# Attention scores in two-part float32r operands, score and maximum products in two 64-row tiles, maxima over two banks, outputs in halves

## The chip, the cores and the metric

One core of a Trainium2 chip runs the whole program. The metric is the device time of the program in microseconds (us). The time before the change is 1278.76 us, the median of 3 runs (1278.35 to 1281.34).

## The reference, cut to what matters

The program is a Hyena layer followed by an attention and mixture-of-experts layer on one sequence of 2048 tokens with 128 channels. The change lies in the attention:

```python
h = _layer_norm(x, ln1_g, ln1_b)
q = ((x @ wq + bq) * HEAD_DIM ** (-0.5)).reshape(b, s, N_HEADS, HEAD_DIM)   # 16 heads of 8
k = (x @ wk + bk).reshape(b, s, N_HEADS, HEAD_DIM)
v = (x @ wv + bv).reshape(b, s, N_HEADS, HEAD_DIM)
scores = jnp.einsum('bqhd,bkhd->bhqk', q, k)       # 2048 x 2048 for each head
p = jax.nn.softmax(scores, axis=-1)
o = jnp.einsum('bhqk,bkhd->bqhd', p, v).reshape(b, s, d)
return o @ wo + bo
```

## The kernel before, in words

Five stages run one after the other: `hyena` (0 to about 198 us of the span), `attention_operands` (198 to 238), `attention` (238 to 1033), `attention_output` and `experts` (to 1276). The change touches `ScoreOperands`, `attention_operands`, `attention` and the scratch tensors in DRAM.

**Operands.** `attention_operands` projects q and k in four column chunks of 512 tokens each (L947, float32 matmuls), and splits each into three bfloat16 parts, so that sums of products of parts reach float32 accuracy. ScalarE writes the first and second part (L874, L864), VectorE the remainders (L912), GpSimd the third part (L847). SyncE stores each finished chunk of 128 x 3 x 512 bfloat16 to DRAM (L837). The values of v stay in SBUF (L926). The next stage begins when all stores have landed.

**Attention.** Work goes in steps. A step is one head and one tile of 128 positions, so there are 16 x 16 = 256 steps. For each step three things are computed:

- Maxima (`max_scores`, L1246): scores of 128 queries against 2048 keys, as four matmuls of 96 rows x 512 columns into a ring of three PSUM banks `ps_m`. VectorE takes each bank's row maximum (L1202). After 16 steps the head's maxima are negated (L1210), split into parts by GpSimd (L1128 to L1134), transposed on TensorE (`turn_neg`, L1261), copied by ScalarE (L1168) and put as extra rows into the q operand by a DMA (L1070).
- Scores (`scores`, L1235): the transposed scores, 128 keys against 2048 queries, with the negated maximum added through the extra rows. They are four matmuls of 512 columns into `ps_s`, two units of two banks. ScalarE takes the exponential of each unit of 1024 columns into `prob` (L1161).
- Outputs (`outputs`, L1263): v against `prob`, four float32 matmuls of 512 columns into the four 32-column tiles of the array (L1271), accumulated in one bank `ps_o` over the 16 steps of a head. The profile shows each float32 matmul as two records. A ones column in v gives the sums. At the end of a head ScalarE copies `ps_o` out (L1173).

The maxima run `AHEAD` = 19 steps ahead of the scores, so the stage begins with 20 steps of maxima alone (L1276). Then a hardware loop of 5 passes with 48 steps each (L1282) issues, for each step, in the order written out by hand: maximum 0, scores of unit 0 (two matmuls), maximum 1, scores of unit 1, maxima 2 and 3, outputs of the step before. The last 15 steps have no maxima (L1300). TensorE carries out its matmuls in this order, and a wait of one holds all behind it. The waits are: a maximum matmul needs the ring's bank read by VectorE; scores need their unit read by ScalarE; outputs need the step's exponentials.

SyncE loads the operands of a head (`load`, L1056): four DMAs with a broadcast in the source, 288 KB for q and three times 96 KB for k. The loads of three heads stand first in SyncE's queue in this stage, the expert weights and the small tables behind them. Later heads are loaded inside the loop, three heads ahead.

## Time and profile before

| | before |
|---|---|
| median of 3 runs | 1278.76 us |
| span of the profiled execution, first to last instruction | 1275.9 us |
| TensorE busy | 1154.1 us (90%) |
| VectorE busy | 1032.4 us (81%) |
| ScalarE busy | 788.8 us (62%) |
| GpSimd busy | 131.3 us (10%) |
| mean granted TensorE clock | 0.942 of full |
| 400 to 900 us: TensorE / VectorE / ScalarE busy | 485.39 / 438.94 / 336.79 of 500 us |

For the profiled execution only its span is given; its own time as a run is not listed apart, so the 2.9 us between span and median stand for what lies around the span. A busy share counts an engine from the first to the last record that covers it. Matmul records overlap, because a matmul's fill and drain are part of its record: the distance of two starts, not the length of a record, is what a matmul costs in a row of matmuls.

### The profile page before, as it was taken

How to read it: one execution, taken by the hardware profiler on the slowest of the kernel's cores; microseconds unless marked ns; L12 is line 12 of the kernel's file. 1: busy time of each engine (PE TensorE's matmuls, PEld its weight loads, DVE VectorE, ACT ScalarE, POOL GpSimd, SP SyncE). 2: the span in 40 equal slices, each digit the busy share in tenths (PEclk: the TensorE clock that was granted, in tenths of full speed). 3: DMA queues.
4: the chain of work that ended last, by engine and by line, in shares of the span. 5: the costliest groups of instructions: out<-in, count | busy, mean ns of one | idle time of the engine just before them, and what ended most of it. 6: DMA issues, size and time to landing. Idle time of an engine off the chain costs nothing. (4 is left out here: it accounts for less than half of the span.)

```text
span 1275.9 us, 20261 instructions
## 1 busy us (share of the span) xinstructions
PE 1154.1 (90%) x6116; PEld 538.1 (42%) x6190; DVE 1032.4 (81%) x1712; ACT 788.8 (62%) x1006; POOL 131.3 (10%) x212
## 2 busy tenths in 40 slices
PE   5799993499999999998999999999999968999994
PEld 2588882112333233332333233323333235777773
DVE  5876668598999799997999799988999577677677
ACT  4652522205766666765766666766766846898874
POOL 1400004711000000000000000000000006221110
PEclk9989996658999999998999999999999988999998
DMA  5140300500000000000000000000000201322001
GB/s 138 69 129 8 69 1 9 175 20 1 23 2 22 24 1 22 22 6 19 22 1 22 24 2 21 22 17 8 22 3 1 66 7 34 118 74 74 33 33 34
DMA packets 25328, 44.66 MB, mean 35 GB/s; under 512 B 5908, under 2 KB 19412, under 8 KB 23280
## 3 DMA queue, kind: packets, MB, share of 16 engines
q1 hardware_dynamic: 21965, 42.11, 11.0%
q10 hardware_dynamic: 3228, 1.18, 0.5%
q8 instruction: 64, 1.05, 0.3%
q14 instruction: 39, 0.32, 0.1%
q0 software_dynamic: 32, 0.00, 0.0%
HBM read 33.40 MB, written 5.37 MB: 30 GB/s over the span
## 5 line engine op out<-in xcount | busy, mean ns | idle before, releaser
L1202 DVE TENSOR_REDUCE at_maxes<-ps_m 128x1 f32<-128x512 f32 x1040 | 668.2, 687 | 93.0 <-PE ps_m L1254 90.9
L1161 ACT ACTIVATE at_prob<-ps_s 128x1024 f32<-128x1024 f32 x512 | 496.5, 1021 | 222.1 <-PE ps_s L1242 210.2
L1254 PE MATMUL ps_m<-so_k,so_q 96*128 96x512 bf16 x1040 | 377.5, 401 | 30.9 <-DMA so_k<-scr_k 18.1
L1242 PE MATMUL ps_s<-so_q,so_k 128*128 128x512 bf16 x950 | 290.8, 382 | 4.4 <-issue 0.5
L1271 PE MATMUL ps_o<-at_prob,so_v 128*32 128x512 f32 x2048 | 275.7, 608 | 0.6 <-ACT at_prob L1161 0.6
L1254 PEld LDWEIGHTS ps_m<-so_k,so_q 96*128 96x128 bf16 x1040 | 101.0, 97 | 347.3 <-DVE at_maxes L1202 223.9
L1242 PEld LDWEIGHTS ps_s<-so_q,so_k 128*128 128x128 bf16 x1024 | 98.5, 99 | 106.2 <-ACT at_prob L1161 19.8
L1632 ACT ACTIVATE ex_hid<-ps_h,ex_b_e 128x512 f32<-128x512 f32 x128 | 90.5, 707 | 31.7 <-PE ps_h L1810 29.2
L1633 ACT ACTIVATE ex_hid_hi<-ps_h,ex_b_e 128x512 fp32r<-128x512 f32 x128 | 91.1, 711 | 0.0
L1271 PEld LDWEIGHTS ps_o<-at_prob,so_v 128*32 128x32 f32 x2048 | 40.6, 108 | 111.1 <-issue 109.1
L1594 DVE TENSOR_TENSOR ex_hid_lo<-ex_hid,ex_hid_hi 128x512 fp32r<-128x512 f32 x112 | 84.2, 793 | 0.0
L1128 POOL TENSOR_TENSOR so_neg_parts<-at_neg,at_zeros 128x16 bf16<-128x16 f32 x16 | 3.5, 222 | 571.1 <-DVE at_neg L1210 571.1
L1810 PE MATMUL ps_h<-h_T_hi,ew_w_hi 128*128 128x512 f32 x128 | 51.9, 405 | 2.0 <-PEq L1321 1.9
L1737 DVE TENSOR_TENSOR ex_y_gated<-ps_y,ex_gate_b 128x512 f32<-128x512 f32 x28 | 19.3, 691 | 41.4 <-PE ps_y L1836 41.4
L1833 PE MATMUL ps_y<-ex_hid_hi,ew_w_hi 128*128 128x512 f32 x128 | 50.9, 398 | 0.0
L1810 PE MATMUL ps_h<-h_T_lo,ew_w_hi 128*128 128x512 f32 x128 | 50.8, 397 | 0.0
L1810 PE MATMUL ps_h<-h_T_hi,ew_w_lo 128*128 128x512 f32 x128 | 50.7, 396 | 0.0
L446 ACT ACTIVATE hy_buf_b<-hy_ps 128x512 f32<-128x512 f32 x24 | 18.1, 752 | 52.4 <-PE hy_ps L690 34.0
L1833 PE MATMUL ps_y<-ex_hid_hi,ew_w_lo 128*128 128x512 f32 x128 | 50.0, 391 | 0.0
L482 DVE COPY hy_buf_b<-hy_ps 128x512 f32<-128x512 f32 x24 | 19.3, 806 | 27.2 <-PE hy_ps L690 15.6
L1836 PE MATMUL ps_y<-ex_hid_lo,ew_w_hi 128*128 128x512 f32 x128 | 37.8, 403 | 2.1 <-DVE ex_hid_lo L1594 1.6
L446 ACT ACTIVATE hy_buf_a<-hy_ps 128x512 f32<-128x512 f32 x26 | 22.9, 882 | 24.6 <-PE hy_ps L620 13.7
(271 smaller groups left out, 1054.4 us busy)
## 6 DMA issues: line engine op xcount, KB each, us to landing
ex_gate_b<-scr_gate SPq DMA_DIRECT2D x8, 1024.0 KB, 4.7
so_q<-scr_q SPq DMA_DIRECT2D x16, 288.0 KB
so_k<-scr_k SPq DMA_DIRECT2D x48, 96.0 KB
ew_w<-in_L_ffn_w_dram SPq DMA_DIRECT2D x16, 256.0 KB, 3.5
hy_m_fwd<-in_c_fwd_dram SPq DMA_DIRECT2D x1, 2112.0 KB, 8.0
hy_m_inv_i<-in_c_inv_dram SPq DMA_DIRECT2D x1, 2112.0 KB, 8.6
hy_spec_re<-hy_spec_re SPq DMA_DIRECT2D x2, 1056.0 KB, 7.1
hy_spec_im<-hy_spec_im SPq DMA_DIRECT2D x2, 1056.0 KB, 11.7
```

The lines of the kernel that those rows point to most:

```text
L446: act.activation(dst, src, ACT.Copy).then_inc(act_taken, 1)
L1161: act.activation(prob[n % 3][:, 2 * BANK * half:2 * BANK * (half + 1)], ps_s[:, half, :], ACT.Exp)\
L1202: dve.tensor_reduce(maxes[:, n % NT, c:c + 1], ps_m[:, (n * CHUNK + c) % 3, :], AX.X, ALU.max)\
L1242: ins = pe.matmul(ps_s[:, half, BANK * c:BANK * (c + 1)], k_op[b][:, P * k:P * (k + 1)], q_op[b][:, at:at + BANK], start=True, stop=True)
L1254: pe.matmul(ps_m[:, (n * CHUNK + c) % 3, :], q_op[b][0:MROW, P * i:P * (i + 1)], k_op[b][0:MROW, BANK * c:BANK * (c + 1)], start=True, sto ...
L1271: ins = pe.matmul(ps_o[32 * j:32 * j + 32, :], v_op[b][:, k, :], prob[n % 3][:, BANK * j:BANK * (j + 1)], start=(k == 0), stop=(k == NT - 1))
L1594: return eng.tensor_tensor(hid_lo[n % 2][f][:, :], hid[n % 2][f][:, :], hid_hi[n % 2][f][:, :].bitcast(F32), ALU.subtract)
L1632: act.activation(hid[n % 2][f][:, :], ps_h[:, f, :], ACT.Relu, bias=b1_e[b][:, f:f + 1])
L1633: act.activation(hid_hi[n % 2][f][:, :], ps_h[:, f, :], ACT.Relu, bias=b1_e[b][:, f:f + 1])\
L1810: ins = pe.matmul(dst, lhs, rhs, start=(i == 0), stop=(i == len(terms) - 1))
L1833: pe.matmul(dst, w[p][:, f, :], hid_hi[n % 2][f][:, :], start=(f == 0 and p == "hi"), stop=False)
L1836: ins = pe.matmul(dst, w["hi"][:, f, :], hid_lo[n % 2][f][:, :], start=False, stop=(f == FT - 1))
```

## The change

q and k are kept in two float32r parts instead of three bfloat16 parts (`PARTS` = 2). ScalarE writes the first part straight from PSUM with the bias, VectorE the second part as the rest; the factor of q is put into the weights before. The operands have 2 x 2 x 8 = 32 rows, and are loaded twice, to rows 0 to 31 for the scores (with two rows of the negated maximum behind) and to rows 64 to 95 for the maxima (with one row of zeros behind), so that score matmuls lie in the array's rows 0 to 63 and maximum matmuls in its rows 64 to 127. `ps_m` becomes two units of two banks, one maximum each; `ps_s` three units of one bank, one exponential each. TensorE's order in a step becomes: score 0, maximum 0, score 1, maximum 1, score 2, maximum 2, outputs of the left half of the columns, maximum 3, score 3, outputs of the right half. The maxima run 20 steps ahead instead of 19. The diff, cut to its core:

```diff
+            act.wait_ge(scaled_ready, 1)
+                act.wait_ge(pe_unit, u.number(f"{name}{n}") + 1)
+                act.activation(part[name][:, 0, cols(n)], bank(f"{name}{n}"), ACT.Identity, bias=bias[name][:, 0:1])\
+                   .then_inc(hi_ready, 1)
...
+            dve.tensor_scalar(w["q"][:, :], w["q"][:, :], HD ** -0.5, None, ALU.mult)
+            dve.tensor_scalar(bias["q"][:, :], bias["q"][:, :], HD ** -0.5, None, ALU.mult).then_inc(scaled_ready, 1)
+            dve.wait_ge(scaled_ready, 1)
...
+            for m, (n, name) in enumerate(names):
+                dve.wait_ge(hi_ready, m + 1)
+                dve.scalar_tensor_tensor(out=part[name][:, 1, cols(n)], in0=bank(f"{name}{n}"),
+                                         scalar=bias[name][:, 0:1], in1=part[name][:, 0, cols(n)].bitcast(F32),
+                                         op0=ALU.add, op1=ALU.subtract).then_inc(lo_ready, 1)
...
-PARTS = 3
+PARTS = 2
 ROWS = PARTS * PARTS * HD
-MROW = 96
-assert ROWS <= MROW
+MAX_AT = 64
+assert ROWS == 32
 G = 3
-AHEAD = NT + 3
+AHEAD = NT + 4
...
-        ps_s = ctx.enter_context(nc.psum_tensor("ps_s", [P, 2, 2 * BANK], F32))
-        ps_m = ctx.enter_context(nc.psum_tensor("ps_m", [P, 3, BANK], F32))
+        ps_s = ctx.enter_context(nc.psum_tensor("ps_s", [P, 3, BANK], F32))
+        ps_m = ctx.enter_context(nc.psum_tensor("ps_m", [P, 2, 2 * BANK], F32))
...
-        N_LOAD = 4
-        TURN = 13
-
-
-        FREE_SCORE, FREE_MAX, FREE_PROB = 2, 3, 3
+        N_LOAD = 6
+        TURN = 12
+        TURN_AT = CHUNK - 1
+
+
+        FREE_SCORE, FREE_MAX, FREE_PROB = 3, 2, 3
+
+        def score_bank(n, c):
+            return ps_s[:, (n * CHUNK + c) % 3, :]
...
-                q = scr["q"][bass.ds(h, 1)].rearrange("o e a t -> (o e a) t")
-                sp.dma_start(q_op[b][0:ROWS, :],
-                             q.rearrange("(o r) t -> o r t", o=1).to_broadcast([PARTS, PARTS * HD, L]))\
-                  .then_inc(op_loaded[b], 16)
-                for c in range(PARTS):
-                    k = scr["k"][bass.ds(h, 1), :, c:c + 1].rearrange("o e c t -> (o e) c t")
-                    sp.dma_start(k_op[b][PARTS * HD * c:PARTS * HD * (c + 1), :],
-                                 k.to_broadcast([HD, PARTS, L]))\
+                k = scr["k"][bass.ds(h, 1)].rearrange("o e c t -> (o e c) t")
+                for base in (0, MAX_AT):
+                    sp.dma_start(k_op[b][base:base + ROWS, :].bitcast(F32),
+                                 k.rearrange("(o r) t -> o r t", o=1).to_broadcast([PARTS, PARTS * HD, L]))\
                       .then_inc(op_loaded[b], 16)
+                    for a in range(PARTS):
+                        q = scr["q"][bass.ds(h, 1), :, a:a + 1].rearrange("o e a t -> (o e) a t")
+                        at = base + PARTS * HD * a
+                        sp.dma_start(q_op[b][at:at + PARTS * HD, :].bitcast(F32), q.to_broadcast([HD, PARTS, L]))\
+                          .then_inc(op_loaded[b], 16)
 
             def neg_rows(h, b):
                 sp.wait_ge(neg_T_ready, h + 1)
-                sp.dma_start(q_op[b][MROW:MROW + PARTS, :], neg_T[:, :]).then_inc(row_loaded, 16)
+                sp.dma_start(q_op[b][ROWS:ROWS + PARTS, :].bitcast(F32), neg_T[:, :].bitcast(F32)).then_inc(row_loaded, 16)
...
+            def exps(s, n, units=range(CHUNK)):
+
+                for c in units:
+                    act.wait_ge(score_ready, s * CHUNK + (c + 1))
+                    if c == 0:
                         act.wait_ge(pv_done, s + 1)
-                    act.activation(prob[n % 3][:, 2 * BANK * half:2 * BANK * (half + 1)], ps_s[:, half, :], ACT.Exp)\
+                    act.activation(prob[n % 3][:, BANK * c:BANK * (c + 1)], score_bank(n, c), ACT.Exp)\
...
+                        exps(it * body + (q + 1), q + 1, range(0, 2))
+                        take_neg(it * G + (q // NT + 1), q + 1)
+                        exps(it * body + (q + 1), q + 1, range(2, CHUNK))
+                    else:
+                        exps(it * body + (q + 1), q + 1)
...
+                for half in range(2):
+                    dve.wait_ge(max_mm, t * 2 + (half + 1))
+                    dve.tensor_reduce(maxes[:, n % NT, half:half + 1], ps_m[:, half, :], AX.X, ALU.max)\
...
-            def scores(s, n, halves=range(2)):
+            def score(s, n, c):
 
                 b, k = n // NT % G, n % NT
-                for half in halves:
-                    pe.wait_ge(exp_done, s * 2 + (half + 1))
-                    for c in range(2):
-                        at = BANK * (2 * half + c)
-                        ins = pe.matmul(ps_s[:, half, BANK * c:BANK * (c + 1)], k_op[b][:, P * k:P * (k + 1)],
-                                        q_op[b][:, at:at + BANK], start=True, stop=True)
-                    ins.then_inc(score_ready, 1)
-
-            def max_scores(t, n, it, banks=range(CHUNK)):
+                pe.wait_ge(exp_done, s * CHUNK + (c + 1))
+                pe.matmul(score_bank(n, c), k_op[b][0:ROWS + PARTS, P * k:P * (k + 1)],
+                          q_op[b][0:ROWS + PARTS, BANK * c:BANK * (c + 1)], start=True, stop=True)\
+                  .then_inc(score_ready, 1)
+
+            def max_score(t, n, it, c):
 
 
                 b, i = n // NT % G, n % NT
-                if i == 0 and banks[0] == 0:
+                if i == 0 and c == 0:
                     pe.wait_ge(op_loaded[b], (it + n // NT // G + 1) * (16 * N_LOAD))
-                for c in banks:
-                    pe.wait_ge(max_done, t * CHUNK + (c + 1))
-                    pe.matmul(ps_m[:, (n * CHUNK + c) % 3, :], q_op[b][0:MROW, P * i:P * (i + 1)],
-                              k_op[b][0:MROW, BANK * c:BANK * (c + 1)], start=True, stop=True).then_inc(max_mm, 1)
-
-            def turn_neg(h, s):
+                if c % 2 == 0:
+                    pe.wait_ge(max_done, t * 2 + (c // 2 + 1))
+                rows = slice(MAX_AT, MAX_AT + ROWS + 1)
+                ins = pe.matmul(ps_m[:, c // 2, BANK * (c % 2):BANK * (c % 2 + 1)], q_op[b][rows, P * i:P * (i + 1)],
+                                k_op[b][rows, BANK * c:BANK * (c + 1)], start=True, stop=True)
+                if c % 2 == 1:
+                    ins.then_inc(max_mm, 1)
+
+            def turn_neg(h, s, n, c=TURN_AT):
 
                 pe.wait_ge(neg_ready, h + 1)
-                pe.wait_ge(exp_done, s * 2 + 2)
-                pe.transpose(ps_t[:, 0:P], neg_parts[:, :], ident_b[:, :]).then_inc(neg_turned, 1)
-
-            def outputs(s, n, h):
+                pe.wait_ge(exp_done, s * CHUNK + (c + 1))
+                pe.matmul(score_bank(n, c)[:, 0:P], neg_parts[:, :], ident_r[:, :], start=True, stop=True)\
+                  .then_inc(neg_turned, 1)
+
+            def outputs(s, n, h, half):
 
                 b, k = n // NT % G, n % NT
-                if k == 0:
-                    pe.wait_ge(v_ready, h + 1)
-                    pe.wait_ge(o_taken, h + 1)
-                pe.wait_ge(exp_done, s * 2 + (FREE_SCORE + 2))
+                if half == 0:
+                    if k == 0:
+                        pe.wait_ge(v_ready, h + 1)
+                        pe.wait_ge(o_taken, h + 1)
+                    pe.wait_ge(exp_done, s * CHUNK + (FREE_SCORE + CHUNK))
+                w = BANK // 2
                 for j in range(CHUNK):
-                    ins = pe.matmul(ps_o[32 * j:32 * j + 32, :], v_op[b][:, k, :],
-                                    prob[n % 3][:, BANK * j:BANK * (j + 1)], start=(k == 0), stop=(k == NT - 1))
-                ins.then_inc(pv_done, 1)
+                    ins = pe.matmul(ps_o[32 * j:32 * j + 32, w * half:w * (half + 1)], v_op[b][:, k, :],
+                                    prob[n % 3][:, BANK * j + w * half:BANK * j + w * (half + 1)],
+                                    start=(k == 0 and half == 0), stop=(k == NT - 1), skip_group_check=True)
+                if half == 1:
+                    ins.then_inc(pv_done, 1)
 
             pe.nop().then_inc(pv_done, FREE_PROB)
             for t in range(AHEAD + 1):
-                max_scores(t, t, 0)
+                for c in range(CHUNK):
+                    max_score(t, t, 0, c)
                 if t == NT + 1:
-                    turn_neg(0, 0)
+                    turn_neg(0, 0, 0, 0)
+            pe.wait_ge(neg_T_ready, 1)
             pe.wait_ge(row_loaded, 16)
-            scores(0, 0)
+            for c in range(CHUNK):
+                score(0, 0, c)
             with pe.Fori(0, loops) as it:
                 for q in range(body):
                     n = q + 1
+                    s = it * body + n
                     if n % NT == 0:
                         pe.wait_ge(row_loaded, it * (16 * G) + (n // NT + 1) * 16)
 
                     m = n + AHEAD
-                    turned = q % NT == TURN
-                    if turned:
-                        turn_neg(it * G + (q // NT + 1), it * body + n)
-                    max_scores(it * body + m, m, it, [0])
-                    scores(it * body + n, n, [0])
-                    max_scores(it * body + m, m, it, [1])
-                    if turned:
+                    t = it * body + m
+                    for c in range(CHUNK - 1):
+                        score(s, n, c)
+                        max_score(t, m, it, c)
+                    if q % NT == TURN:
+                        turn_neg(it * G + (q // NT + 1), s, n)
+                    outputs(it * body + q, q, it * G + q // NT, 0)
+                    max_score(t, m, it, CHUNK - 1)
+                    if q % NT == TURN:
                         pe.wait_ge(neg_T_ready, it * G + (q // NT + 2))
-                    scores(it * body + n, n, [1])
-                    max_scores(it * body + m, m, it, [2, 3])
-                    outputs(it * body + q, q, it * G + q // NT)
+                    score(s, n, CHUNK - 1)
+                    outputs(it * body + q, q, it * G + q // NT, 1)
             for s in range(loops * body + 1, N_STEP):
-                scores(s, s)
-                outputs(s - 1, s - 1, NH - 1)
-            outputs(N_STEP - 1, N_STEP - 1, NH - 1)
+                for c in range(CHUNK - 1):
+                    score(s, s, c)
+                outputs(s - 1, s - 1, NH - 1, 0)
+                score(s, s, CHUNK - 1)
+                outputs(s - 1, s - 1, NH - 1, 1)
+            for half in range(2):
+                outputs(N_STEP - 1, N_STEP - 1, NH - 1, half)
```

## Rows read from the trace of the kernel before

**Rows 1.** The page, costliest groups: operation, shapes, count | busy, mean ns | idle before it.
```profile
L1202 DVE TENSOR_REDUCE at_maxes<-ps_m 128x1 f32<-128x512 f32 x1040 | 668.2, 687 | 93.0 <-PE ps_m L1254 90.9
L1271 PE MATMUL ps_o<-at_prob,so_v 128*32 128x512 f32 x2048 | 275.7, 608 | 0.6 <-ACT at_prob L1161 0.6
```
**Rows 2.** Timeline of one loop step: start us, us, engine, line, operation, count [idle before].
```profile
602.99 1.06 PE L1271 MATMUL ps_o<-at_prob,so_v 128*32 128x512 f32 x8
603.98 0.10 PEld L1254 LDWEIGHTS ps_m<-so_k,so_q 96*128 96x128 bf16 x1 [0.84 <-DVE at_maxes L1202]
604.22 0.60 PE L1242 MATMUL ps_s<-so_q,so_k 128*128 128x512 bf16 x2
604.42 2.59 DVE L1202 TENSOR_REDUCE at_maxes<-ps_m 128x1 f32<-128x512 f32 x4 [0.25 <-PE ps_m L1254]
605.30 0.59 PE L1254 MATMUL ps_m<-so_k,so_q 96*128 96x512 bf16 x2
605.83 1.06 PE L1271 MATMUL ps_o<-at_prob,so_v 128*32 128x512 f32 x8
```
**Rows 3.** Timeline of the steps of maxima alone.
```profile
246.73 38.54 PE L1254 MATMUL ps_m<-so_k,so_q 96*128 96x512 bf16 x65 [18.08 <-DMA so_k<-scr_k]
247.38 37.76 DVE L1202 TENSOR_REDUCE at_maxes<-ps_m 128x1 f32<-128x512 f32 x63 [13.42 <-PE ps_m L1254]
...
286.02 9.65 DVE L1202 TENSOR_REDUCE at_maxes<-ps_m 128x1 f32<-128x512 f32 x16
286.77 0.10 PEld L1254 LDWEIGHTS ps_m<-so_k,so_q 96*128 96x128 bf16 x1 [0.87 <-DVE at_maxes L1202]
```
**Rows 4.** Timeline of float32r matmuls in the experts, the first after a pause.
```profile
1097.44 0.19 PEld L1810 LDWEIGHTS ps_h<-h_T_hi,ew_w_hi 128*128 128x128 f32 x1
1097.45 0.50 PE L1810 MATMUL ps_h<-h_T_hi,ew_w_hi 128*128 128x512 f32 x1
1097.79 0.40 PE L1810 MATMUL ps_h<-h_T_lo,ew_w_hi 128*128 128x512 f32 x1
...
1098.95 0.39 PE L1810 MATMUL ps_h<-h_T_hi,ew_w_hi 128*128 128x512 f32 x1
```
**Rows 5.** Timeline of ScalarE and VectorE after the loop.
```profile
999.20 2.28 DVE L1226 TENSOR_TENSOR z<-z,ho_bo 128x2048 f32<-128x2048 f32 x1
999.23 0.60 ACT L1173 ACTIVATE at_o_out<-ps_o 128x512 f32<-128x512 f32 x1
...
1003.91 3.90 ACT L1161 ACTIVATE at_prob<-ps_s 128x1024 f32<-128x1024 f32 x4 [0.27 <-PE ps_s L1242]
...
1008.08 3.90 ACT L1161 ACTIVATE at_prob<-ps_s 128x1024 f32<-128x1024 f32 x4 [0.27 <-PE ps_s L1242]
```
**Rows 6.** Timeline at the start of a loop pass, and around a transposed maximum.
```profile
436.08 0.10 PEld L1254 LDWEIGHTS ps_m<-so_k,so_q 96*128 96x128 bf16 x1 [3.39 <-issue]
...
989.40 1.07 PE L1271 MATMUL ps_o<-at_prob,so_v 128*32 128x512 f32 x8
...
992.43 1.06 PE L1271 MATMUL ps_o<-at_prob,so_v 128*32 128x512 f32 x8
```
**Rows 7.** Windows, TensorE alone: from:to, us, busy (records), granted clock, DMA share, GB/s.
```profile
62.00:66.00 4.00, 3.14 (x15) 0.51 0.00 0
114.00:118.00 4.00, 3.33 (x30) 1.00 0.00 0
```
**Rows 8.** Windows: us, busy (records) of PE, PEld, DVE, ACT, POOL, clock, DMA share, GB/s.
```profile
235.00:236.00 1.00, 0.00 (x0) 0.00 (x0) 0.00 (x0) 0.00 (x0) 0.00 (x0) 0.50 1.09 382
242.00:243.00 1.00, 0.00 (x0) 0.00 (x0) 0.00 (x0) 0.00 (x0) 0.81 (x3) 0.50 0.41 131
260.00:270.00 10.00, 10.00 (x18) 1.76 (x17) 10.00 (x18) 2.30 (x4) 0.00 (x0) 0.50 0.04 11
```
**Rows 9.** Timeline of SyncE's queue: first store of parts, first load of operands.
```profile
224.18 0.64 SPq L837 DMA_DIRECT2D scr_q<-op_part_q  x1
...
238.48 0.93 SPq L1059 DMA_DIRECT2D so_q<-scr_q  x1
```

113 lines of the change are left out of this document (31 added, 82 removed).

## The prediction

> **What bounds the kernel now.** I read the page's costliest groups first: the maxima keep VectorE 668 us and each takes 687 ns [rows 1], so VectorE, with four of them per step, is close to the limit. Then the timeline of one loop step, to see who waits for whom [rows 2]. Outputs start at 602.99 and again at 605.83, so a step is 2.84 us, and TensorE has no gap in it: eight bfloat16 matmuls from 603.98 on (0.22 us each from start to start, 1.32 us for the six up to 605.30), 0.10 us between the last of them and the outputs, and the outputs, 602.99 to 603.98, 0.99 us. VectorE is idle 0.25 of a step and waits for TensorE. TensorE bounds the loop, VectorE would at some 2.6. The loop's 240 steps are 681 us of the 1275.9 us span. The rest of the stage: 20 steps of maxima alone, where a reduction follows another every 0.598 us (37.76 us for 63) [rows 3], bounded by VectorE; and 15 steps without maxima, bounded by ScalarE: 4.17 us for two, 1003.91 to 1008.08 [rows 5].
>
> The sum is a difference against the profiled execution. Its span is 1275.9 us, the median 1278.76; the 2.9 us around the span stay, so I add the difference to the median.
>
> **The loop step after the change, if the tiles run side by side.** Prices first. A float32r matmul of 512 columns costs 0.23 us from start to start (1097.79 to 1098.95, five matmuls), nearly as a bfloat16 one [rows 4]. But the first after a pause costs more: its weight load starts at 1097.44 and the next matmul at 1097.79, 0.35 us, so 0.11 to 0.12 us of weight load lie bare; I take 0.11. Of the outputs' 0.99 us, 2048 columns at 2.4 GHz are 0.85; 0.14 is filling and emptying. Half the columns take 0.43 less, so half outputs cost 0.99 - 0.43 = 0.56. A reduction over 1024 columns is not in the trace. VectorE took 2.28 us for 2048 columns in SBUF [rows 5] and 0.687 for 512 in PSUM, a slope of 1.04 ns a column, so 1.22 us; the bounds are 1.20 and 1.29 (two of now, end to start).
>
> TensorE alone: after the outputs the weights of score 0 and maximum 0 lie bare (0.22), two more pairs start behind (0.46), the third pair's columns 0.23, 0.10 to change to the outputs, outputs 0.56, again 0.22, 0.23 and 0.10, outputs 0.56: 2.68 us.
>
> VectorE alone: two reductions, about 2 x 1.13 = 2.26 us. ScalarE: a unit of 512 columns takes 0.60 us, as the copy at 999.23 does [rows 5], four at most 2.4. Both are shorter, so I look for a loop through the waits. Maximum 2 may not start before the reduction of the second half of the step before has ended, since that half has only one buffer; and between maximum 2 and maximum 3 stand the first half of the outputs and two changes of tile shape, while VectorE can begin only when maximum 3 is done. The loop is:
>
> - from the end of a reduction to the released weight load, 0.06 (a reduction from 286.02 ends at 286.71, the load starts at 286.77) [rows 3];
> - bare weights 0.11, maximum 2's columns 0.23, change 0.10;
> - half outputs 0.56;
> - bare weights of maximum 3, 0.11, and from its start to VectorE's start 0.43 (0.44 from the weight load at 603.98 to 604.42, with 0.01 of bare load in it) [rows 2];
> - the reduction, 1.22.
>
> Sum 2.82 us. It is longer than TensorE's 2.68, so TensorE waits ahead of maximum 2, and behind it score 3 and both outputs wait, and ScalarE for score 3. So the step falls by only 0.02 us, 5 us in 240 steps: the time saved on TensorE becomes a wait for VectorE. Bounds of the step: without bare weights and changes 2.82 - 0.42 = 2.40; with tiles one after the other 3.38 (below).
>
> The trace of before has no two matmuls in different row tiles. Nearest are the outputs: four column tiles at once, eight records in 1.06 us where one has 608 ns [rows 1, 2]. I take it that row tiles do the same. The bare 0.10 and the 0.14 belong to changes between the full array and 32-column tiles; I take them for the change from 64-row tiles too, and there are four in a step instead of two.
>
> The Trainium skill, "TensorEngine Tiling (Array Packing)", Key Properties, says that a change of tiling mode, not of tile, drains the engine. The 0.10 and 0.14 [rows 2] agree; with a free change the sum would be 2.62.
>
> **The other parts.**
>
> - Operands stage. One ScalarE and one VectorE operation per chunk replace five operations on three engines, so GpSimd leaves and the first store comes, by my estimate, 3 us earlier than 224.18 [rows 9]. The stores grow from 8 x 384 KB to 8 x 512 KB, 4.2 MB. At 350 GB/s, between the mean of before and the 382 GB/s seen [rows 8], that is 12 us, plus some 2 us to start and land: the next stage begins at about 235 instead of 238.48 [rows 9]. -3.5 us; bounds -6 and +1. The scaling of the weights (a 128 x 128 operation on VectorE, ahead of h's evacuation) is in it with 0.3 us.
> - First load. Maxima start 8.25 us after the first load's issue, 238.48 to 246.73 [rows 3, 9], behind 576 KB. The load becomes 1024 KB in six DMAs instead of four. At the 131 GB/s seen then [rows 8] 448 KB more are 3.4 us, two issues more some 1.5: +5 us; bounds 0 and +12. Later loads have some 45 us a head and stay hidden; SyncE's queue holds the row of negated maxima only behind loads issued a turn earlier. The expert weights behind the first loads come later, but ScalarE needs them only before the first transposed maximum, some 40 us on.
> - Maxima alone. The granted clock is 0.50 there, the 1.2 GHz level [rows 8], where 512 columns are 0.43 us. The loop of one half: 0.06 + 0.11 + 0.43, then 0.65 from the second matmul's start to VectorE (246.73 to 247.38 [rows 3]), 1.22: 2.47 a step. 21 steps are 51.9 us against 20 x 2.39 = 47.8. +4; bounds 0 (VectorE back to back, 21 x 2.26) and +6.
> - Transposed maxima. A step with one is 3.03 us now, 989.40 to 992.43, 0.19 over the others [rows 6]. After, the transpose stands between maximum 2 and maximum 3, in the binding loop, as a full-array matmul with a change and bare weights of its own, and waits for the step's first exponential: some 0.4. The 15 turns cost +3 us; bounds 0 and +8. The negation and two instead of four GpSimd operations lie in VectorE's slack.
> - The last 15 steps. TensorE: 0.11 + 0.69 + 0.10 + 0.56 + 0.11 + 0.23 + 0.10 + 0.56 = 2.46, over ScalarE's, against 4.17 / 2 = 2.085 now [rows 5]. +5.5 us; bounds -1 and +7.
> - Starts of loop passes: TensorE stands up to 3.39 us at the branch [rows 6], four times. I leave it; a pass has 16 instead of 8 output records a step, so more to fetch: 0 to +5, taken as 0.
>
> The Trainium skill, "DMA: Bandwidth & Descriptors", on why a DMA increments its semaphore by 16, says that a DMA is spread over the largest number of engines up to 16 that divides the slowest dimension of both sides. By it the loads of k would go over two engines only, and my estimate of the first load would be +8 instead of +5.
>
> Sum: -5 - 3.5 + 5 + 4 + 3 + 5.5 = +9. Forecast 1278.8 + 9 = 1288 us.
>
> **Rivals.**
>
> 1. Faster: the bare weights vanish because weights of one row tile load while the other works, also across a wait, and the changes of mode shorten. For it: a 64-row tile is a shorter way through the array, and weight loads run ahead in the trace [rows 4]. Against: the weight load is what waits for VectorE in the rows (0.87 us of idle before L1254 at 286.77 [rows 3]). The step would be 2.82 - 0.22 = 2.60: 53 us less in the loop; with half of the extra cost in the other parts, 1278.8 - 57 + 7 = 1229 us. It is on the faster side from a step below 2.78 on.
> 2. Slower: row tiles overlap only in part. From a pair of 0.23 to one of 0.31, TensorE's own 2.68 becomes 3.00 and binds: +43 us, 1331 us. TensorE takes over above 0.265 a pair. For it: no row shows two row tiles. The Trainium skill, "TensorE: Matmul & The Clock Gate", Part 3, has four row tiles of 32 rows at 3.07 times the speed of one; by that share my estimate for two is 0.30 a pair.
> 3. Slower: no overlap of the tiles. Eight matmuls at 0.23, bare weights 0.22, two times 0.66: 3.38 us a step, 0.54 more: +130 us and the rest, 1418 us.
> 4. Slower: the clock. TensorE now waits in each step. At 0.50 its own loop is 4.34 us (pairs 0.43, outputs 0.99). The clock was 0.51 at 62 to 66 us with few matmuls before, and 0.50 all through the maxima alone, but 1.00 at 114 to 118 with 3.33 of 4 us busy [rows 7, 8]. With a third of the time low the step is 3.33: 1410 us.
>
> **How the numbers follow.** The forecast 45% (its own range 1270 to 1305), rival 1 20% (1215 to 1265), rival 2 12% (1305 to 1345), rivals 3 and 4 9% each, anything else 5%. The range takes in most of the first three: 1225 to 1345. About 0.3%, 4 us, is what a measurement can tell here. Faster by more: rival 1, a third of the forecast's case and a little of the rest, 0.38; within: 0.12; slower: 0.50.
>
> **What would show it.** The timeline of a step after: period near 2.82; a weight load of L1254's successor that waits for VectorE once a step, and two reductions of 1.22 us with some 0.4 us idle before the second of them; score and maximum records that start 0.1 us apart. A wait of TensorE for nothing and VectorE idle longer speaks for rivals 2 or 3; a granted clock under 0.9 in the loop for rival 4; reductions that follow each other at once, or a period of 2.6, for rival 1. The stage's start, its first reduction and the last 15 steps show the other terms one by one. The forecast is wrong if the step leaves 2.75 to 2.9.

## The result: 1681.67 us, 31.5% slower, with TensorE's clock at its lower level through the whole attention

The changed kernel takes 1681.67 us (median of 4 runs, 1680.95 to 1683.53) against 1278.67 us for the kernel before in the same comparison; the ratio is 1.315, with an interval from 1.3131 to 1.3168. The forecast was 1288 us with a range up to 1345. It was wrong, by 394 us.

The page of the profile after, with the rows that answer to [rows 1]: operation, shapes, count | busy, mean ns | idle before it. PEclk is the granted clock in 40 slices of the span, in tenths.

```profile
PEclk9999865555555555555555555555555555799998
L1176 DVE TENSOR_REDUCE at_maxes<-ps_m 128x1 f32<-128x1024 f32 x522 | 637.1, 1224 | 497.9 <-PE ps_m L1226 497.8
L1131 ACT ACTIVATE at_prob<-ps_s 128x512 f32<-128x512 f32 x1024 | 556.8, 597 | 553.6 <-PE ps_s L1213 531.7
L1226 PE MATMUL ps_m<-so_k,so_q 33*128 33x512 f32 x1044 | 633.4, 708 | 28.9 <-DMA so_q<-scr_q 24.7
L1248 PE MATMUL ps_o<-at_prob,so_v 128*32 128x256 f32 x4096 | 554.8, 633 | 1.2 <-issue 1.2
```

The first line tells the result: from the seventh slice to the 34th, the end of the attention, the clock is a row of fives. The reduction is what it was priced at (1224 ns for 1.22 us), yet VectorE now idles 497.9 us ahead of it instead of 93.0, nearly always for a maximum product. ScalarE idles 553.6 us, most of it for scores. TensorE idles 28.9 us ahead of the maximum products, most of it for the first load, and 1.2 us ahead of the outputs: it hardly waits, it is slow.

One step in the timeline of TensorE, and the window of 500 us (busy us and records of PE, PEld, DVE, ACT, POOL, then granted clock, DMA share, GB/s). They answer to [rows 2, 8]:

```profile
601.28 1.08 PE L1248 MATMUL ps_o<-at_prob,so_v 128*32 128x256 f32 x8
602.29 0.79 PE L1226 MATMUL ps_m<-so_k,so_q 33*128 33x512 f32 x1
602.30 0.79 PE L1213 MATMUL ps_s<-so_q,so_k 34*128 34x512 f32 x1
...
604.62 0.62 PE L1213 MATMUL ps_s<-so_q,so_k 34*128 34x512 f32 x1
604.62 0.62 PE L1226 MATMUL ps_m<-so_k,so_q 33*128 33x512 f32 x1
605.05 0.62 PE L1226 MATMUL ps_m<-so_k,so_q 33*128 33x512 f32 x1
605.60 1.08 PE L1248 MATMUL ps_o<-at_prob,so_v 128*32 128x256 f32 x8
...
400.00:900.00 500.00, 494.96 (x2723) 175.46 (x2725) 278.23 (x234) 251.21 (x466) 5.12 (x21) 0.50 0.05 17
```

The queue of SyncE and the first maximum product of the changed kernel, which answer to [rows 9, 3]:

```profile
235.02 0.83 SPq L1033 DMA_DIRECT2D so_k<-scr_k  x1
...
254.06 2.07 PE L1226 MATMUL ps_m<-so_k,so_q 33*128 33x512 f32 x4 [24.74 <-DMA so_q<-scr_q]
```

Three things are to be seen in the step. A score and a maximum product that stand next to each other (a pair) start together, to 0.01 us, and the next pair follows 0.43 us later (604.62 to 605.05), which is 512 columns at 1.2 GHz for both: the two row tiles run side by side completely. The step is 4.32 us, 601.28 to 605.60. And the clock is 0.50, the 1.2 GHz level, while matmul records cover 495 of 500 us of TensorE.

Where the 403.3 us between the spans (1275.9 and 1679.2) went can be read from the starts of the groups. `ps_o` is copied out once a head; "copy" stands for that.

| stretch | before, us | after, us | difference |
|---|---|---|---|
| to the first maximum product | 246.73 | 254.06 | +7.33 |
| from there to the first outputs | 51.91 | 56.32 | +4.41 |
| to the first copy | 43.95 | 68.17 | +24.22 |
| from the first to the 15th copy | 656.64 | 989.84 | +333.20 |
| to the copy of the last head | 32.83 | 66.51 | +33.68 |

That is 402.8 us; what follows, the experts above all, costs the same as before. So 391 of the 403 us lie in the steps that have outputs.

### The profile page after: what moved, and what is told of

It is laid out like the page before. It is cut to its first block and busy times, and to the rows that moved or that the text cites. A ratio compares the mean times of both kernels' runs of the same rounds, so it can differ in the third digit from the quotient of the medians.

```text
span 1679.2 us, 24384 instructions
## 1 busy us (share of the span) xinstructions
PE 1551.8 (92%) x8242; PEld 729.8 (43%) x8242; DVE 998.6 (59%) x1192; ACT 841.3 (50%) x1506; POOL 116.0 (7%) x172
## 5 line engine op out<-in xcount | busy, mean ns | idle before, releaser
L1176 DVE TENSOR_REDUCE at_maxes<-ps_m 128x1 f32<-128x1024 f32 x522 | 637.1, 1224 | 497.9 <-PE ps_m L1226 497.8
L1131 ACT ACTIVATE at_prob<-ps_s 128x512 f32<-128x512 f32 x1024 | 556.8, 597 | 553.6 <-PE ps_s L1213 531.7
L1226 PE MATMUL ps_m<-so_k,so_q 33*128 33x512 f32 x1044 | 633.4, 708 | 28.9 <-DMA so_q<-scr_q 24.7
L1213 PE MATMUL ps_s<-so_q,so_k 34*128 34x512 f32 x1024 | 623.6, 708 | 9.4 <-issue 7.1
L1248 PE MATMUL ps_o<-at_prob,so_v 128*32 128x256 f32 x4096 | 554.8, 633 | 1.2 <-issue 1.2
L1213 PEld LDWEIGHTS ps_s<-so_q,so_k 34*128 34x128 f32 x1024 | 285.1, 308 | 254.9 <-ACT at_prob L1131 219.4
L1226 PEld LDWEIGHTS ps_m<-so_k,so_q 33*128 33x128 f32 x1044 | 287.1, 306 | 248.7 <-issue 194.0
L1248 PEld LDWEIGHTS ps_o<-at_prob,so_v 128*32 128x32 f32 x4096 | 103.2, 139 | 274.1 <-ACT at_prob L1131 150.0
L1102 POOL TENSOR_TENSOR so_neg_parts<-at_neg,at_zeros 128x16 fp32r<-128x16 f32 x16 | 3.5, 220 | 799.9 <-DVE at_neg L1184 799.9
L1798 PE MATMUL ps_h<-h_T_lo,ew_w_hi 128*128 128x512 f32 x128 | 51.1, 399 | 0.0
L482 DVE COPY hy_buf_b<-hy_ps 128x512 f32<-128x512 f32 x24 | 19.3, 806 | 25.9 <-PE hy_ps L690 15.5
```

The source lines that it names most:

```text
L1131: act.activation(prob[n % 3][:, BANK * c:BANK * (c + 1)], score_bank(n, c), ACT.Exp)\
L1176: dve.tensor_reduce(maxes[:, n % NT, half:half + 1], ps_m[:, half, :], AX.X, ALU.max)\
L1213: pe.matmul(score_bank(n, c), k_op[b][0:ROWS + PARTS, P * k:P * (k + 1)], q_op[b][0:ROWS + PARTS, BANK * c:BANK * (c + 1)], start=True, st ...
L1226: ins = pe.matmul(ps_m[:, c // 2, BANK * (c % 2):BANK * (c % 2 + 1)], q_op[b][rows, P * i:P * (i + 1)], k_op[b][rows, BANK * c:BANK * (c + ...
L1248: ins = pe.matmul(ps_o[32 * j:32 * j + 32, w * half:w * (half + 1)], v_op[b][:, k, :], prob[n % 3][:, BANK * j + w * half:BANK * j + w * ( ...
L1798: ins = pe.matmul(dst, lhs, rhs, start=(i == 0), stop=(i == len(terms) - 1))
```

## The experiments

### 1. Rows: the same products over 64 rows, the added ones zero

Rows 34 to 63 and 97 to 127 of both operands hold zeros; nothing else changes.

```diff
-                pe.matmul(score_bank(n, c), k_op[b][0:ROWS + PARTS, P * k:P * (k + 1)],
-                          q_op[b][0:ROWS + PARTS, BANK * c:BANK * (c + 1)], start=True, stop=True)\
+                pe.matmul(score_bank(n, c), k_op[b][0:64, P * k:P * (k + 1)],
+                          q_op[b][0:64, BANK * c:BANK * (c + 1)], start=True, stop=True)\
...
-                rows = slice(MAX_AT, MAX_AT + ROWS + 1)
+                rows = slice(MAX_AT, P)
```

> The changed kernel, with the score matmuls over all 64 rows of the upper tile and the maximum matmuls over all 64 of the lower (the added rows hold zeros, as do both operands there). Nothing else moves. Theory R (the granted clock stays at 0.50 because the matmuls of the loop use few of the array's rows, 34 and 33): clock 1.00 in the loop, step 2.82 us as the prediction's loop gives it, and 1681.7 - 240 x 1.50 - some 25 for the last steps = about 1297 us. Theory S (the clock stays where the loop finds it) and theory H (the halves and the pauses around them hold it down): no change, step 4.32, 1682 us.

Measured: 1303.54 us (1301.96 to 1305.11, 2 runs), 378 us less, with a mean clock of 0.926 instead of 0.621; theory R had forecast about 1297. Timeline of one step of this kernel, its window, and ScalarE's copies of finished outputs:

```profile
602.59 0.64 PE L1248 MATMUL ps_o<-at_prob,so_v 128*32 128x256 f32 x8
603.16 0.50 PE L1226 MATMUL ps_m<-so_k,so_q 64*128 64x512 f32 x1
603.16 0.50 PE L1213 MATMUL ps_s<-so_q,so_k 64*128 64x512 f32 x1
603.59 0.64 PE L1248 MATMUL ps_o<-at_prob,so_v 128*32 128x256 f32 x8
604.16 0.50 PE L1213 MATMUL ps_s<-so_q,so_k 64*128 64x512 f32 x1
604.50 0.39 PE L1213 MATMUL ps_s<-so_q,so_k 64*128 64x512 f32 x1
604.97 0.18 PEld L1226 LDWEIGHTS ps_m<-so_k,so_q 64*128 64x128 f32 x1 [0.29 <-DVE at_maxes L1176]
604.98 0.50 PE L1226 MATMUL ps_m<-so_k,so_q 64*128 64x512 f32 x1
605.40 0.64 PE L1248 MATMUL ps_o<-at_prob,so_v 128*32 128x256 f32 x8
...
400.00:900.00 500.00, 484.23 (x3997) 199.97 (x3994) 408.40 (x343) 367.32 (x686) 7.35 (x30) 0.96 0.09 26
...
542.84 0.60 ACT L1144 ACTIVATE at_o_out<-ps_o 128x512 f32<-128x512 f32 x1
588.02 0.60 ACT L1144 ACTIVATE at_o_out<-ps_o 128x512 f32<-128x512 f32 x1
641.18 0.60 ACT L1144 ACTIVATE at_o_out<-ps_o 128x512 f32<-128x512 f32 x1
```

The order, the number and the columns of the matmuls are those of the changed kernel; only the rows that they use differ, and they hold zeros. The clock goes from 0.50 to 0.96 and 378 of the 403 us go with it. So it is shown that the time was lost to the clock, and that in this order of the loop the rows in use decide its level. What it is about the rows that counts for the chip is not shown; experiments 2 and 7 tell more of it. The step is 2.81 us, where the prediction had 2.82. The copies are 45.18 us apart for a head of 16 steps, and 53.16 us where a pass of the loop begins in between.

### 2. Halves or whole, and a start with a full array

Two other reasons for the low clock: the shorter outputs and the greater number of tile changes, and the way the loop begins (from the low level of the maxima alone it might never climb). The first kernel issues the outputs in one piece again, the second issues 40 matmuls over the full array ahead of the first scores.

```diff
-                    outputs(it * body + q, q, it * G + q // NT, 0)
                     max_score(t, m, it, CHUNK - 1)
...
-                    outputs(it * body + q, q, it * G + q // NT, 1)
+                    outputs(it * body + q, q, it * G + q // NT)
```

> The changed kernel with the outputs of a step in one piece at its end, four matmuls of 512 columns as before the change, instead of two halves: two changes of tile shape fewer per step. Theory H (pauses): clock 1.00, TensorE's own loop 0.22 + 0.92 + 0.10 + 0.99 = 2.23 us, VectorE's 2.26 to 2.4, so a step near 2.4 and about 1200 us. Theories R and S: clock stays 0.50, step 0.22 + 4 x 0.43 + 0.10 + 1.86 = 3.9 us, about 1580 us.

```diff
+            for i in range(40):
+                pe.matmul(ps_o[:, :], ident_r[:, :], ew.w1_part[0]["hi"][:, 0:BANK], start=True, stop=True)
             for c in range(CHUNK):
                 score(0, 0, c)
```

> The changed kernel with 40 matmuls of 128 rows x 512 columns (float32r, real weights, result not used) ahead of the first scores, so that the loop begins at the high clock. They cost 10 to 17 us. Theory S: the clock is 1.00 from the burst to the end of the loop, step 2.82, about 1310 us. Theory R and H: the clock falls back to 0.50 within the first steps of the loop and the step is 4.32, about 1695 us.

Measured: 1648.70 us (1647.04 to 1650.37, 2 runs) and 1694.45 us (1694.15 to 1694.76, 2 runs), both at 0.50 from 400 to 900 us. Theory H fell: whole outputs save 33 us and leave the clock where it was. (Theory R's time for them, 1580, was 69 us short: a step is 4.15 us, from outputs at 599.41 to 603.56, and not 3.9.) Theory S, that the loop keeps the level that it finds, fell as well, by the second kernel. Windows of the kernel with the burst:

```profile
315.00:320.00 5.00, 5.00 (x23) 3.73 (x21) 0.00 (x0) 0.21 (x1) 0.00 (x0) 1.00 0.00 0
320.00:322.00 2.00, 1.78 (x8) 0.73 (x7) 0.01 (x1) 2.00 (x5) 0.00 (x0) 0.95 0.00 0
322.00:326.00 4.00, 4.00 (x22) 1.46 (x24) 2.44 (x2) 1.93 (x4) 0.00 (x0) 0.50 0.00 0
```

The burst did raise the clock to 1.00. It was lost again by 322, within the first step of pairs and after the first four scores, where TensorE was covered 1.78 of 2.00 us, and it stayed lost while TensorE was covered 4.00 of 4. To enter at the upper level is not enough. One entry doesn't show whether this loop could hold that level if it kept it over its first steps; experiment 7 has a loop with the same rows that could.

### 3. Without the row tiles

Maximum products over 96 rows and scores over all 128, from row 0, one after the other, with one copy of the operands; parts, halves and two-bank maxima as in the change.

```diff
-MAX_AT = 64
+MAX_AT = 0
+MROW = 96
...
-                for base in (0, MAX_AT):
+                for base in (0,):
```

> The changed kernel without row tiles: the 32 operand rows are loaded once, rows 32 to 95 and 98 to 127 are zeros, the negated maximum lies in rows 96 and 97, the maximum matmuls use 96 rows and the score matmuls 128, one after the other, as before the change. Still float32r, halves, two-bank maxima. Theory R: clock 1.00, step 8 x 0.23 + 0.22 + 2 x 0.66 = 3.38 us, about 1415 us. If float32r or the halves hold the clock down instead: 0.50, step 8 x 0.43 + 0.22 + 2 x 1.09 = 5.8 us, about 2050 us.

Measured: 1432.86 us (1431.61 to 1434.10, 2 runs), 18 us over theory R's 1415; clock 0.943, and 0.98 from 400 to 900 us. So float32r and the halves don't hold the clock down. Outputs start at 600.00 and 603.41: a step of 3.41 us, against 3.38 in the prediction's rival for tiles that don't overlap. So the tiles are worth 0.60 us a step (3.41 less 2.81) once the clock is kept, and cost 249 us (1681.67 less 1432.86) when it is not.

### 4. How many rows

Both tiles at 48 rows; and the kernel before with fewer rows, 72 for the maxima and 99 for the scores.

```diff
-                pe.matmul(score_bank(n, c), k_op[b][0:64, P * k:P * (k + 1)],
+                pe.matmul(score_bank(n, c), k_op[b][0:48, P * k:P * (k + 1)],
...
-                rows = slice(MAX_AT, P)
+                rows = slice(MAX_AT, MAX_AT + 48)
```

> As e1_rows64, but both tiles use 48 rows instead of 64 (rows 34 to 47 and 97 to 111 hold zeros). Theory R (rows in use decide, by degrees): either as with 64 rows, clock 0.96, about 1303 us, or as with 34, clock 0.50, 1682 us, or a mix of both levels between these; anything over 64 or under 34 rows' time would speak against it. Rival: what counts is that both tiles are filled to the last row; then 1682 us.

> The kernel before, whose maximum matmuls use 96 rows (24 of zeros) and whose score matmuls use 128 (53 of them zeros): here 72 and 99, only rows that carry numbers. Theory R: fewer rows lower the clock in this kernel too, if they are few enough; at 0.50 throughout a step would be 8 x 0.43 + 0.10 + 1.85 = 5.4 us instead of 2.84, about 1890 us; if 99 and 72 rows still suffice, no change, 1279 us. Rival P (only 64-row tiles have the effect): no change, 1279 us.

Measured: with 48 rows one run of 1312.68 us (mean clock 0.917) and one of 1402.28 (0.832), so the same program came out 90 us apart. The shorter one was profiled. It stood at 0.50 up to about 332 us and at the upper level afterwards, but for the starts of the loop's passes; the kernel with 64 rows rose at 311. Where the longer run lost its time is not shown, as it has no trace. The rival that both tiles must be filled to the last row (1682 us) fell.

```profile
306.00:350.00 44.00, 43.78 (x287) 17.13 (x286) 30.53 (x26) 27.49 (x51) 0.44 (x2) 0.70 0.01 1
350.00:450.00 100.00, 100.00 (x855) 41.70 (x855) 86.94 (x74) 78.26 (x147) 1.47 (x6) 1.00 0.08 25
```

The kernel before with 72 and 99 rows takes 1288.48 us (1283.66 to 1290.26, 5 runs), ratio 1.0063 with an interval from 1.0034 to 1.0091. Its clock is 0.98 from 400 to 900 us, and its copies lie 45.5 us apart as before. So 72 and 99 rows still suffice, as both theories allowed; this run does not tell them apart.

### 5. Whole outputs with 64 rows, and the first load

With the clock kept, are whole outputs better than halves? And the k loads: instead of one DMA whose source repeats (two copies of 16 rows), two plain DMAs of 16 rows each.

```diff
-                    sp.dma_start(k_op[b][base:base + ROWS, :].bitcast(F32),
-                                 k.rearrange("(o r) t -> o r t", o=1).to_broadcast([PARTS, PARTS * HD, L]))\
-                      .then_inc(op_loaded[b], 16)
+                    for a in range(PARTS):
+                        at = base + PARTS * HD * a
+                        sp.dma_start(k_op[b][at:at + PARTS * HD, :].bitcast(F32), k).then_inc(op_loaded[b], 16)
```

> The kernel of e1_rows64 (64 rows in both tiles) with the outputs of a step in one piece at its end. Theory W (at the high clock the step is set by the loop maximum 2 - half outputs - maximum 3 - reduction, 2.82 us): without outputs between maximum 2 and maximum 3 that loop is 0.06 + 0.11 + 0.23 + 0.23 + 0.43 + 1.22, some 2.1 us, and VectorE's two reductions (2.26) or TensorE's 0.22 + 0.92 + 0.10 + 0.99 = 2.23 us bind; a step near 2.35 us, 1303.5 - 240 x 0.46 = about 1195 us, and VectorE over 90% busy in the loop. Rival T (TensorE's own work of a step, 2.68 us with halves, and its low-clock spells set it): two changes fewer and one load of bare weights fewer give 0.3 us less, 2.5 us, about 1230 us.

> As e5_rows64_whole, but each load of k with a broadcast of two in its source becomes two plain DMAs of 16 rows. Theory D (the first load takes 18.9 us instead of 8.3 since the loads of k with the factor 2 in front are spread over few DMA engines): the first maximum comes 8 to 10 us earlier after the first load, and the time falls by as much. Rival: the 1024 KB themselves cost it (448 KB more at 131 GB/s are 3.4 us): then at most 1 us is gained, or two issues more cost 1 us.

Measured: whole outputs with 64 rows 1287.25 us (1284.93 to 1288.06, 5 runs), ratio 1.0066 with an interval from 1.0044 to 1.0087. That is better than halves by 16 us, but 57 to 92 us above both expectations, which had counted engines and not followed the scores' waits. Timeline of one step of this kernel:

```profile
600.58 0.50 PE L1213 MATMUL ps_s<-so_q,so_k 64*128 64x512 f32 x1
...
601.20 2.06 ACT L1131 ACTIVATE at_prob<-ps_s 128x512 f32<-128x512 f32 x4 [0.62 <-PE ps_s L1213]
601.38 2.36 DVE L1176 TENSOR_REDUCE at_maxes<-ps_m 128x1 f32<-128x1024 f32 x2 [0.33 <-PE ps_m L1226]
601.85 0.18 PEld L1213 LDWEIGHTS ps_s<-so_q,so_k 64*128 64x128 f32 x1 [0.44 <-ACT at_prob L1131]
602.27 1.06 PE L1246 MATMUL ps_o<-at_prob,so_v 128*32 128x512 f32 x8
603.27 0.49 PE L1213 MATMUL ps_s<-so_q,so_k 64*128 64x512 f32 x1
```

Score 3 waits for the bank that exponential 0 of the same step reads. The loop is: score 0 starts at 600.58, exponential 0 at 601.20 (0.62), its end and the weights of score 3 at 601.85 (0.65), outputs at 602.27 (0.42), the next score 0 at 603.27 (1.00): 2.69 us, which is the step. VectorE, idle 0.33 of it, is no longer the bound.

The split loads take 13.3 us off: 1273.98 us (1271.58 to 1276.33, 10 runs), ratio 0.9964 with an interval from 0.9951 to 0.9978, so this version is the first below the kernel before. Theory D had 8 to 10 us, all in the wait for the first load. That wait became 7.0 us shorter, 19.6 to 12.6 from issue to first maximum, and the first maximum itself comes 5.5 us earlier. Another 6.2 us are saved at the four starts of loop passes, where the copies lie 51.1 to 52.5 us apart with whole loads and 49.4 to 51.1 with split ones; how loads lengthen a pass's start no run takes apart. The wait for the first load, in the changed kernel and then with the split loads (windows, the last two columns are DMA share and GB/s):

```profile
242.00:254.00 12.00, 0.00 (x0) 0.00 (x0) 0.00 (x0) 0.00 (x0) 10.04 (x21) 0.50 0.29 89
```

```profile
242.00:248.00 6.00, 0.00 (x0) 0.00 (x0) 0.00 (x0) 0.00 (x0) 5.15 (x10) 0.50 0.81 135
248.29 2.07 PE L1226 MATMUL ps_m<-so_k,so_q 64*128 64x512 f32 x4 [18.28 <-DMA so_q<-scr_q]
```

With the repeating source the 16 DMA engines were busy 0.29 of the time, with plain sources 0.81. The first maximum comes at 248.29 instead of 253.81, where it came with whole outputs and repeating sources.

### 6. The order of the loop

Two orders, to take the score loop away. First, score 3 behind the outputs; then also the maximum ahead of the score in each pair.

```diff
+                    outputs(it * body + q, q, it * G + q // NT)
                     if q % NT == TURN:
                         pe.wait_ge(neg_T_ready, it * G + (q // NT + 2))
                     score(s, n, CHUNK - 1)
-                    outputs(it * body + q, q, it * G + q // NT)
```

> The kernel with 64 rows in each tile, outputs in one piece and the k loads split (1273.98 us), with one thing moved: score 3 of a step is issued after the outputs instead of ahead of them. Theory E (the 2.69 us of a step are a loop through score 3: score 0 done .62, exponential 0 .60, score 3 .05 + .42, outputs 1.00; score 3 waits for the bank of score 0 and the outputs and the next score 0 wait behind it): the loop is gone, exponential 0 is long done when score 3 comes. TensorE then has outputs 1.00, score 3 alone .3, three pairs and maximum 3 alone, about 2.5 us; VectorE's two reductions need 2.45. Step 2.52, about 246 steps x -0.17 = -42 us: 1232 us. Rival W (the step is held by the ring of max product, reduction, max product, whatever the scores do): step stays 2.69, 1274 us. Rival A (ScalarE gets exponential 3 late and becomes the limit: 4 x .60 and a gap of .2 to .3): step 2.65, 1264 us.

```diff
-                        score(s, n, c)
                         max_score(t, m, it, c)
+                        score(s, n, c)
```

> As the run before, and in each of the three pairs of a loop step the maximum product is issued ahead of the score, so that score 3 runs beside the next maximum 0, score 0 beside maximum 1, and so on: no product runs alone. Theory E with TensorE at its floor (four pairs .3 and outputs 1.00 = 2.2 us) leaves VectorE as the bound: two reductions of 1.22 = 2.44 and their hand-over: step 2.46, 1218 us. Rival P (the order inside a pair does nothing, since TensorE was no bound any more): as the run before, 1232 us. Rival X: maximum 0 at the head of the queue waits for the first reduction and holds the scores behind it, exponentials start late: step 2.65, 1264 us.

Measured: 1322.39 us for the first (1320.84 to 1326.71, 5 runs), ratio 1.0354 with an interval from 1.0331 to 1.0377. That is slower, and none of the three theories had it. The second: 1258.84 us (6 runs, five of them from 1255.52 to 1259.45, one of 1277.29 with a clock of 0.911 instead of 0.934), ratio 0.9831 with an interval from 0.9811 to 0.9852. Timelines of a step, of the first and of the second:

```profile
600.92 0.50 PE L1213 MATMUL ps_s<-so_q,so_k 64*128 64x512 f32 x1
601.45 2.06 ACT L1131 ACTIVATE at_prob<-ps_s 128x512 f32<-128x512 f32 x4 [2.65 <-PE ps_s L1213]
602.10 0.50 PE L1213 MATMUL ps_s<-so_q,so_k 64*128 64x512 f32 x1 [0.22 <-ACT at_prob L1131]
602.19 0.72 PE L1226 MATMUL ps_m<-so_k,so_q 64*128 64x512 f32 x2
602.84 1.06 PE L1246 MATMUL ps_o<-at_prob,so_v 128*32 128x512 f32 x8
603.84 0.50 PE L1213 MATMUL ps_s<-so_q,so_k 64*128 64x512 f32 x1
```

```profile
602.30 2.07 ACT L1131 ACTIVATE at_prob<-ps_s 128x512 f32<-128x512 f32 x4 [0.54 <-PE ps_s L1213]
...
602.95 0.50 PE L1213 MATMUL ps_s<-so_q,so_k 64*128 64x512 f32 x1
602.95 0.50 PE L1226 MATMUL ps_m<-so_k,so_q 64*128 64x512 f32 x1
603.38 1.07 PE L1246 MATMUL ps_o<-at_prob,so_v 128*32 128x512 f32 x8
604.38 0.50 PE L1213 MATMUL ps_s<-so_q,so_k 64*128 64x512 f32 x1
```

The three score banks make a new loop: score 3 to exponential 3 is 0.53, the exponential and the hand-over 0.65, then comes score 2 of the next step, which needs exponential 3's bank. In the first order maxima 2 and 3 run one after the other behind it, so outputs come 0.74 later, and 1.00 for the outputs closes the loop at 2.92 us. In the second, score 2 and maximum 3 are a pair: 0.43 instead of 0.74, and the step is 2.61. The order inside a pair, which rival P put at nothing, was worth 64 us. Theory E (1218 us) missed by 41, since it had no loop through the score banks. Rival X's 1264 us is near, but by luck: its mechanism was a maximum 0 that waits and holds the scores up, and in the trace maximum 0 starts together with score 3, at 604.38.

### 7. Which of the two products needs the rows

In the order of 1258.84 us, the maxima back to 33 rows; then the scores back to 34 as well.

```diff
-                rows = slice(MAX_AT, P)
+                rows = slice(MAX_AT, MAX_AT + ROWS + 1)
```

> As the run before, but the maximum products use 33 rows again and the scores 64: what the clock follows. Theory N (it follows the rows in use together: 64 + 33 is as little over the 34 + 33 of the changed kernel as 48 + 48, which had both levels): the clock at one level or the other by stretches, 1230 to 1420 us. Theory M (each product counts by itself, scores of 64 rows are enough to hold it up): clock .93, 1218 us as the run before. Theory L (the tile of fewer rows decides): 0.50 through the loop, step 4.1 us, about 1640 us.

> The kernel of 1256.15 us (scores 64 rows, maximum products 33 rows, maximum first, outputs whole, score 3 behind them) with the scores put back to 34 rows, nothing else. Theory M (the rows of the score products alone make the difference): 0.50 through the loop; low-clock step from the low-clock rows of the changed kernel, four pairs at .62 to .79 and outputs whole, about 4.0 us, 246 steps x 1.4 us more than at the high level: about 1610 us. Rival O (the order and the fuller TensorE now hold the clock up, and e11 owed its level to that): 1256 us. Rival B (both count): a mixture, 1300 to 1500 us.

Measured: scores 64 and maxima 33 rows take 1256.15 us (1255.49 to 1261.92, 4 runs), ratio 0.9837 with an interval from 0.9810 to 0.9863: as fast as with 64 rows in both and at a clock of 0.98, as theory M had it (its time, 1218 us, came from the order's expectation and missed with it). With 34 and 33 rows: 1414.39 and 1484.22 us in two runs. Windows of the kernel with 64 and 33 rows, then windows and TensorE's timeline of the run of 1484.22:

```profile
400.00:900.00 500.00, 468.48 (x2871) 184.02 (x2873) 423.60 (x369) 377.87 (x737) 8.05 (x33) 0.98 0.12 27
```

```profile
400.00:690.00 290.00, 287.99 (x1113) 94.23 (x1109) 164.22 (x145) 147.40 (x286) 3.38 (x14) 0.50 0.08 17
700.00:900.00 200.00, 187.65 (x1130) 73.48 (x1128) 166.19 (x145) 148.80 (x290) 3.23 (x13) 0.95 0.14 30
...
712.00:716.00 4.00, 3.81 (x28) 1.57 (x28) 3.25 (x3) 3.23 (x7) 0.00 (x0) 0.97 0.03 6
976.00:980.00 4.00, 4.00 (x14) 0.80 (x10) 2.36 (x2) 1.57 (x3) 0.00 (x0) 0.50 0.26 74
...
706.30 0.79 PE L1226 MATMUL ps_m<-so_k,so_q 33*128 33x512 f32 x1 [1.88 <-issue]
975.08 0.79 PE L1226 MATMUL ps_m<-so_k,so_q 33*128 33x512 f32 x1 [3.35 <-issue]
```

The same 145 reductions take 290 us at 0.50 and 200 us at 0.95, in one execution of one loop. The last two kernels differ only in the rows of the score products, and 30 rows of zeros there are worth at least 158 us (1414.39 less 1256.15). That is the cleanest view of what the rows do.

The trace shows a second thing. In this run the level changes only in the first steps of a pass of the loop. It rose at 712 us, about 5 us behind TensorE's stand of 1.88 us, held the upper level through two passes but for some 7 us at the start of the second, near 840, and fell at 975, at the end of the stand of 3.35 us. So a loop with these rows can hold either level, for a whole pass of 48 steps. With 64 rows in the scores the clock falls at the starts of passes too (experiments 1 and 7), but it was back at the upper level within some 10 us each time. Here it came to the upper level in two passes of five.

That the scores' rows alone decide (theory M, 1610 us) fell, and so did the rival that the order alone does (1256 us). Theory B, that both count, had the time (1300 to 1500 us). But the order of this run and its split loads come together against experiment 2, which had the same rows and whole outputs and stood at 0.50 throughout; TensorE's step at the lower level is nearly the same in both, 4.14 us a step here (66.19 us a head of 16) and 4.21 there (67.4). Which part of the difference lets the clock rise, or whether chance has a share in it, two runs don't show.

## Why the prediction was wrong, point by point

**The step that failed** is the level of the clock in the loop. The forecast's sum took every term of the step at the upper level, and left the lower one to rival 4, with a chance of 9% and a third of the time low, 1410 us. The full price stood there: "At 0.50 its own loop is 4.34 us"; the trace has 4.32. Times 240 steps, the 1.50 us over 2.84 are 360 us; measured are 24.2 + 333.2 = 357 us, and 33.7 more in the last steps, which the prediction hadn't priced at that level. What failed is how it was weighed. The clock was judged by whether TensorE has matmuls to do: 3.33 of 4 us busy gave 1.00 and few matmuls 0.51 [rows 7]. By that the change looked harmless, and it is not: TensorE was covered 494.96 of 500 us at 0.50. What the change took away was rows, 96 and 128 of them down to 33 and 34, and that was in the diff and weighed nowhere. One row of before did speak: the maxima alone, covered 10.00 of 10 us by records of matmuls with 96 rows and yet at 0.50 [rows 8]. (18 matmuls at 0.43 us are 7.7 us of columns, so covered is not the same as dense.) The prediction used it as a price and named it in rival 4, but drew nothing from it for the loop. Rival 4's reason, that TensorE waits in each step, was the wrong one as well: the kernel of experiment 1 has the same waits and 0.96.

**The other terms can be read in experiment 1**, which is the changed kernel with the clock kept. It is 1303.54 us, 15.5 over the forecast.

- Loop step 2.82: measured 2.81. The wait of the third maximum's weights for VectorE is there (0.29 us at 604.97), reductions take 1.22, and the saving of TensorE did turn into a wait. Forecast were -5 us for the loop's steps and +3 for the transposed maxima. The copies lie 45.17 us apart where they lay 45.54, over 14 heads -5.2, with the transposed maxima in it: such a step is 3.09 us, 0.28 over the others where 0.4 was taken.
- Row tiles (rivals 2 and 3): no part of the overlap is missing. From 604.16 to the next pair at 604.50 are 0.34 us, 0.23 of columns and 0.11 of bare weights, and a single float32r matmul costs 0.23 as well [rows 4]. The Trainium skill, "TensorE: Matmul & The Clock Gate", Part 3, has four row tiles at 3.07 times one; no run here has four, and two tiles reach 2.0.
- Changes of shape and bare weights: from half outputs to the pair 0.57 (602.59 to 603.16), from the pair to the next outputs 0.43 (603.16 to 603.59), against 0.56 and 0.44 in the loop that binds. Rival 1, that the bare weights vanish, fell. But TensorE's own sum of 2.68 counted the bare weights of a pair twice, 0.22, and the trace has them side by side, 0.11 once: TensorE's own work is some 2.46 us. As VectorE's loop bound the step, this did not show in the time. The figures for free changes, 2.62 and 2.40, are off in the same small way: the sum of 2.82 holds a change as 0.10 and another as 0.14, so without them it is 2.58, and without bare weights too 2.36.
- Operands stage -3.5: in the changed kernel the loads are issued from 235.02 on instead of 238.48 [rows 9], -3.5.
- First load +5: from the issue, 235.02, to the first maximum, 254.06, are 19.04 us in the changed kernel, where 8.25 were before: +10.8. This was the second step that missed, by 5.8 us. The prediction scaled the bytes at 131 GB/s, which was one microsecond of before; from 235 to 254 us 89 GB/s moved. The Trainium skill, "DMA: Bandwidth & Descriptors", on why a DMA increments its semaphore by 16, has a DMA spread over the largest number of engines up to 16 that divides the slowest dimension of both sides; the estimate by it was +8. Plain sources of 16 rows instead of 2 x 16 raised the DMA share from 0.29 to 0.81, the way in which that rule points.
- Maxima alone +4: 56.3 us to the first outputs against 51.9, +4.4. The clock was 0.50 there, as before.
- Last 15 steps +5.5: 38.0 us from the 15th copy to the last against 32.8, +5.2.
- Loop passes, taken as 0 with a bound of +5: this was the third miss. Of the 14 distances between copies of before, ten are 45.5 to 45.6 and four are 49.1 to 52.2, so a pass costs 4.8 us on the mean. In experiment 1 the four are 52.8 to 53.2, 7.8 us over the rest. That is +12.3 in the loop. At the start of a pass TensorE stands for some microseconds and the clock falls to the lower level: for about 10 us each time in experiment 1 (0.55 in the window from 590 to 600 us), where before it was 3 to 7 us in three passes and not at all in the fourth.

In experiment 1 the first maximum comes at 253.1, so operands and first load are +6.3 together (+1.5 forecast). With the other terms as measured (+4.4 for the maxima alone, +1.0 up to the first copy, -5.2, +12.3, +5.2) the sum is +24.0, against 24.2 between the spans. Of the 15 us over the forecast's +9, the passes are 12.3 and the first load 4.8, and -2.2 come back from the loop's steps and transposed maxima.
